# A shorter pipeline at the head of a two-layer transformer: mask summed in one go, routing five steps behind and seven deep, value weights split beside the keys

## The edit

- The linear stage starts in another order: VectorE sums all four chunks of the mask in one go, masks weight chunks 0 and 1, and takes the third tile's statistics before the last two low parts; GpSimd masks chunks 2 and 3.
- Routing starts in step 5 instead of 6 (the second normalization's statistics come one step earlier too), and is 7 steps deep instead of 9: the third normalization follows its input in the same step and is applied and transposed in the next two.
- The constants of the routing are set in step 4, one step before it starts, instead of inside its first step.
- The first two weight pieces are loaded before input tile 8, and the pieces are split from step 4 on. Pieces 16 to 23, for the values, are no longer split in the steps but beside the tasks that follow the last step, one per task, and loaded between the stores of the keys.

The number of steps falls from 31 to 28, and the first key and value task moves from step 23 to step 20.

```diff
-FIRST_ROUTED = 6
+FIRST_ROUTED = 5
 ROUTED_GAP = 0
 KV_PIECES = (KV_DOWN + 2 * KV_UP) // KV_PIECE
-FIRST_PIECE = 7
+FIRST_PIECE = 4
+HEAD_PIECES = (KV_DOWN + KV_UP) // KV_PIECE
 HEAD_FILL = 32
...
         load_next(sp)
         for t in range(4, TILES):
+            if t == 8:
+                sp.wait_ge(self.w_lo_done, KC)
+                load_piece(sp, 0)
+                load_piece(sp, 1)
             self.load_tile(sp, t)
...
         self.normalize(act, 1)
         weight(1)
+        weight(2)
         self.turned_hi(act, 1)
-        weight(2)
         weight(3)
...
         self.ln.power(pool, 0)
         self.ln.power(pool, 1)
+        pool.wait_ge(self.on_done, 1)
+        self.masked_weight(pool, 2)
+        self.masked_weight(pool, 3)
+        self.ln.power(pool, 2)
         pool.wait_ge(self.bias_loaded, 16)
     def pool_body(self, pool, i):
+        if 3 <= i < 5:
+            self.ln.power(pool, i)
         if 0 <= i - 2 < TILES:
             t = i - 2
             pool.wait_ge(self.h_done, t + 1)
             pool.tensor_tensor(tile_of(self.x, t), tile_of(self.x, t), self.bias[:, :], ALU.add).then_inc(self.xb_done, 1)
-        if 0 <= i - 5 < TILES:
-            self.ln_next.variance(pool, i - 5)
-            self.ln_next.power(pool, i - 5)
-        if 2 <= i < TILES:
+        if 5 <= i < TILES:
             self.ln.power(pool, i)
+        if 0 <= i - 4 < TILES:
+            self.ln_next.variance(pool, i - 4)
+            self.ln_next.power(pool, i - 4)
+
+    def masked_weight(self, eng, c):
+        per_chunk = HID // BLOCK
+        eng.wait_ge(self.w_loaded[c], 16)
+        blocks = self.w_raw[:, c, :].rearrange("p (n b) -> p n b", b=BLOCK)
+        on = self.block_on[:, c * per_chunk:(c + 1) * per_chunk].unsqueeze(2).to_broadcast([P, per_chunk, BLOCK])
+        eng.tensor_tensor(blocks, blocks, on, ALU.mult).then_inc(self.masked[c // 2], 1)
     def statistics(self, dve, t):
...
-            dve.wait_ge(self.w_loaded[c], 16)
-            blocks = self.w_raw[:, c, :].rearrange("p (n b) -> p n b", b=BLOCK)
-            on = self.block_on[:, c * per_chunk:(c + 1) * per_chunk].unsqueeze(2).to_broadcast([P, per_chunk, BLOCK])
-            dve.tensor_tensor(blocks, blocks, on, ALU.mult).then_inc(self.masked, 1)
+        def normalized(t):
+            self.statistics(dve, t)
+            self.ln.aggregate(dve, t)
+            self.ln.variance(dve, t)
         def weight_lo(c):
             dve.wait_ge(self.w_hi_done, c + 1)
             lo_part(dve, [w[:, c, :] for w in self.w0], self.w_raw[:, c, :]).then_inc(self.w_lo_done, 1)
-        dve.memset(self.same_block[:, :], 0.0).then_inc(self.block_zeroed, 1)
-        dve.wait_ge(self.block_zeroed, 1)
+        dve.memset(self.same_block[:, :], 0.0).then_inc(self.same_done, 1)
+        dve.wait_ge(self.same_done, 1)
         for q in range(0, P, BLOCK):
             last = dve.memset(self.same_block[q:q + BLOCK, q:q + BLOCK], 1.0)
-        last.then_inc(self.const_done, 1)
-        self.statistics(dve, 0)
-        self.ln.aggregate(dve, 0)
-        self.ln.variance(dve, 0)
-        rows(0)
-        rows(1)
-        rows(2)
-        self.turned_lo(dve, 0)
-        rows(3)
-        self.statistics(dve, 1)
-        self.ln.aggregate(dve, 1)
-        self.ln.variance(dve, 1)
+        last.then_inc(self.same_done, 1)
+        normalized(0)
+        for c in range(KC):
+            rows(c)
+        normalized(1)
         dve.wait_ge(self.blocks_done, 1)
         dve.tensor_scalar(self.block_on[:, :], self.ps_b, 0.0, None, ALU.is_gt).then_inc(self.on_done, 1)
         dve.wait_ge(self.on_done, 1)
-        weight(0)
-        weight(1)
+        self.masked_weight(dve, 0)
+        self.masked_weight(dve, 1)
+        self.turned_lo(dve, 0)
         weight_lo(0)
-        weight(2)
         weight_lo(1)
+        normalized(2)
+        weight_lo(2)
         self.turned_lo(dve, 1)
-        weight(3)
-        weight_lo(2)
         weight_lo(3)
...
             dve.wait_ge(self.xb_done, t + 1)
             dve.tensor_tensor(tile_of(self.x, t), self.ps_y[:, t % 2, :], tile_of(self.x, t), ALU.add).then_inc(self.x_done, 1)
-        if 0 <= i - 5 < TILES:
-            wait_alone(dve, self.x_done, i - 5 + 1, self.consts)
-            self.ln_next.stats(dve, self.x[:, i - 5:i - 4, :], i - 5)
-        if 2 <= i < TILES:
+        if 3 <= i < TILES:
             self.statistics(dve, i)
-        if 0 <= i - 5 < TILES:
-            self.ln_next.aggregate(dve, i - 5)
+        if 0 <= i - 4 < TILES:
+            wait_alone(dve, self.x_done, i - 4 + 1, self.consts)
+            self.ln_next.stats(dve, self.x[:, i - 4:i - 3, :], i - 4)
         if 2 <= i - 2 < TILES:
             self.turned_lo(dve, i - 2)
-        if 2 <= i < TILES:
+        if 3 <= i < TILES:
             self.ln.aggregate(dve, i)
             self.ln.variance(dve, i)
+        if 0 <= i - 4 < TILES:
+            self.ln_next.aggregate(dve, i - 4)
     def flip(self, pe, t):
...
 class RoutedBias:
-    DEPTH = 9
+    DEPTH = 7
     STEPS = TILES + ROUTED_GAP + DEPTH
...
     def set_constants(self, pool, linear):
         pool.wait_ge(linear.w_lo_done, KC)
-        pool.wait_ge(linear.ln.shift_done, FIRST_ROUTED + 1)
+        pool.wait_ge(linear.ln_next.shift_done, 1)
         pool.memset(self.weights.expert_bias[EXPERTS:P, :], 0.0).then_inc(self.zeroed, 1)
...
         eng.wait_ge(self.weights.loaded, 48)
     def pool_body(self, pool, i):
-        t = self.tile(i - 7)
+        t = self.tile(i - 6)
         if t is not None:
             if t >= 2:
                 pool.wait_ge(self.tn_done, t - 1)
             self.ln_next.apply(pool, self.h_next[:, t % 2, :], tile_of(self.x, t), t).then_inc(self.h_next_done, 1)
-        t = self.tile(i - 6)
-        if t is not None:
-            self.ln_next.variance(pool, t)
-            self.ln_next.power(pool, t)
         t = self.tile(i - 3)
         if t is not None:
             pool.wait_ge(self.inv_done, t + 1)
...
                                self.inv_total[:, t:t + 1], ALU.mult, ALU.mult).then_inc(self.scaled_factors, 1)
             pool.wait_ge(self.scaled_factors, t + 1)
             pool.tensor_scalar(self.combined[:, t % 2, 0:1], self.combined[:, t % 2, 0:1], 1.0, None, ALU.add).then_inc(self.combined_done, 1)
+        t = self.tile(i - 5)
+        if t is not None:
+            self.ln_next.variance(pool, t)
+            self.ln_next.power(pool, t)
     def act_body(self, act, i):
...
                 act.wait_ge(self.mix_done, t - 1)
             act.activation(self.chosen_t[:, t % 2, :], self.ps_c[:, 0:P], ACT.Copy).then_inc(self.ctc_done, 1)
-        t = self.tile(i - 9)
+        t = self.tile(i - 7)
         if t is not None:
...
             act.activation(self.ht[:, t % 2, :], self.ps_t, ACT.Copy).then_inc(self.ht_done, 1)
     def dve_body(self, dve, i):
-        t = self.tile(i - 6)
-        if t is not None:
-            wait_alone(dve, self.x_done, t + 1, self.ln.ready)
-            self.ln_next.stats(dve, self.x[:, t:t + 1, :], t)
-            self.ln_next.aggregate(dve, t)
         t = self.tile(i - 3)
         if t is not None:
             wait_alone(dve, self.exp_done, t + 1, self.ln.ready)
...
             if t >= 2:
                 dve.wait_ge(self.exp_done, t - 1)
             dve.tensor_tensor(self.logits[:, t % 2, :], self.ps_l[:, 0:EXPERTS], self.weights.logit_bias[:, :], ALU.add).then_inc(self.lb_done, 1)
-        t = self.tile(i - 9)
+        t = self.tile(i - 5)
+        if t is not None:
+            wait_alone(dve, self.x_done, t + 1, self.ln.ready)
+            self.ln_next.stats(dve, self.x[:, t:t + 1, :], t)
+        t = self.tile(i - 7)
         if t is not None:
             dve.wait_ge(self.hi_done, t + 1)
             lo_part(dve, self.tokens(t), self.transposed()).then_inc(self.lo_done, 1)
...
         if t is not None:
             dve.wait_ge(self.lb_done, t + 1)
             dve.tensor_reduce(self.neg_max[:, t % 2:t % 2 + 1], self.logits[:, t % 2, :], AX_X, ALU.max, negate=True).then_inc(self.max_done, 1)
+        t = self.tile(i - 5)
+        if t is not None:
+            self.ln_next.aggregate(dve, t)
     def await_turn_bank(self, pe):
...
             pe.transpose(self.ps_c[:, 0:P], self.chosen[:, t % 2, :], self.ident[:, :]).then_inc(self.ct_done, 1)
             self.in_turn_bank = (self.ctc_done, t + 1)
-        t = self.tile(i - 9)
+        t = self.tile(i - 7)
         if t is not None:
...
                     if s >= 2:
                         linear.pool_body(pool, s)
-                    if i == 0:
+                    if s == 4:
                         routed.set_constants(pool, linear)
                     routed.pool_body(pool, i)
-                    if 0 <= p < KV_PIECES:
+                    if 0 <= p < HEAD_PIECES:
                         piece_lo_part(pool, p)
+                for p in range(HEAD_PIECES, KV_PIECES):
+                    piece_lo_part(pool, p)
                 query.make(pool, 0)
```

(30 more changed lines are left out.)

## What the kernel has to compute

```python
# layer 0, "attention": a linear map whose weight is masked by blocks of 32 x 32
bm = mask.reshape(Nb, BH, Kb, BW).sum(axis=(1, 3)) > 0
w = (weight.reshape(Nb, BH, Kb, BW) * bm[:, None, :, None]).reshape(N, K)
x = x + einsum('bsk,nk->bsn', layernorm(x), w) + bias
# layer 0, "ffn": top 8 of 64 experts, each only a bias row
flat = layernorm(x).reshape(T, H)
scores = softmax(einsum('th,eh->te', flat, router_weight) + router_bias)
topk_w, topk_idx = top_k(scores, 8)
x = x + flat * topk_w.sum(-1) + einsum('te,eh->th', w_dense, expert_bias)
# layer 1: latent keys and values (Wk_down, Wv_down, Wk_up, Wv_up), causal attention, gated feed-forward
h = layernorm(x)
k, v = up(down(h))
...
```

## The kernel as it stood

| | |
|---|---|
| time, median of 3 | 1680.99 us (1680.58 to 1681.02) |
| the profiled execution | 1679.91 us, span 1678.0 us |
| TensorE matmuls, busy | 1631.0 us, 97% of the span |
| VectorE | 1164.2 us, 69% |
| ScalarE | 924.4 us, 55% |
| GpSimd | 843.8 us, 50% |

### Its profile

The page is one execution under the profiler, slowest core; times in us unless marked ns, Lnnn a source line. Parts: engine busy times, 40 slices in busy tenths (PEclk is TensorE's granted clock), DMA queues, the critical chain, the costliest instruction groups (busy, mean ns, idle before and its releaser), DMA issues. The chain is left out here.

```text
span 1678.0 us, 26468 instructions
## 1 busy us (share of the span) xinstructions
PE 1631.0 (97%) x8298; PEld 1370.3 (82%) x8298; DVE 1164.2 (69%) x2990; ACT 924.4 (55%) x2464; POOL 843.8 (50%) x1257
## 2 busy tenths in 40 slices
PE   6989999999999999999999999999999899999999
PEld 4868887788888888888888888888888788877887
DVE  6883254776776776667667767767767588787776
ACT  3764455665765665666566556657657443434432
POOL 4883003634634644544445346446446297708752
PEclk9999999999999999999999999999999999999999
DMA  5011754111111111134111111111110021113111
GB/s 170 26 29 60 274 178 145 51 63 38 51 64 38 41 51 54 46 101 163 64 40 50 63 39 51 63 39 51 64 38 26 32 76 63 39 32 113 51 51 50
DMA packets 62489, 114.98 MB, mean 69 GB/s; under 512 B 5584, under 2 KB 25040, under 8 KB 58256
## 3 DMA queue, kind: packets, MB, share of 16 engines
q1 hardware_dynamic: 62352, 113.30, 20.4%
HBM read 84.97 MB, written 28.31 MB: 68 GB/s over the span
## 5 line engine op out<-in xcount | busy, mean ns | idle before, releaser
L1854 PE MATMUL ps_q<-kv_w_hi,o_hi 128*128 128x512 f32 x512 | 203.5, 397 | 4.5 <-DVE o_lo L72 4.5
L1854 PE MATMUL ps_q<-kv_w_lo,o_hi 128*128 128x512 f32 x512 | 200.0, 391 | 0.0
L1854 PE MATMUL ps_q<-kv_w_hi,o_lo 128*128 128x512 f32 x512 | 199.7, 390 | 0.0
L72 POOL TENSOR_TENSOR kv_w_lo<-w_raw,kv_w_hi 128x512 fp32r<-128x512 f32 x128 | 163.1, 1291 | 57.3 <-ACT kv_w_hi L67 57.3
L1796 PE MATMUL ps_q<-h_hi,kv_w_hi 128*128 128x512 f32 x448 | 181.9, 406 | 3.0 <-PEq L1092 1.5
L1796 PE MATMUL ps_q<-h_lo,kv_w_hi 128*128 128x512 f32 x448 | 175.4, 392 | 0.0
L1796 PE MATMUL ps_q<-h_hi,kv_w_lo 128*128 128x512 f32 x448 | 175.0, 391 | 0.0
L67 ACT ACTIVATE kv_w_hi<-w_raw 128x512 fp32r<-128x512 f32 (+1 forms) x240 | 126.6, 566 | 64.1 <-POOL w_raw L260 62.8
L1383 POOL TENSOR_SCALAR prob<-prob,inv_sum 128x128 f32<-128x128 f32 x256 | 95.3, 372 | 103.6 <-DVE inv_sum L1601 103.3
L67 ACT ACTIVATE o_hi<-ps_o 128x512 fp32r<-128x512 f32 x128 | 76.3, 596 | 127.2 <-PE ps_o L1836 127.1
L1439 ACT ACTIVATE prob<-prob,neg_max 128x128 f32<-128x128 f32 x256 | 100.2, 392 | 83.0 <-DVE neg_max L1596 83.0
(11 more groups left out here) (236 smaller groups left out, 4868.1 us busy)
## 6 DMA issues: line engine op xcount, KB each, us to landing
w_raw<-in_wq_g SPq DMA_DIRECT2D x16, 1024.0 KB, 4.8
w_raw<-in_wo_g SPq DMA_DIRECT2D x16, 1024.0 KB, 4.7
k_raw<-k_scratch SPq DMA_DIRECT2D x32, 256.0 KB, 3.4
v_raw<-v_scratch SPq DMA_DIRECT2D x32, 256.0 KB, 3.8
f_gate_raw<-in_gate_c SPq DMA_DIRECT2D x10, 512.0 KB, 4.9
f_up_raw<-in_up_c SPq DMA_DIRECT2D x10, 512.0 KB, 3.6
f_down_raw<-in_down_c SPq DMA_DIRECT2D x10, 512.0 KB, 4.0
x<-in_x SPq DMA_DIRECT2D x16, 256.0 KB, 2.8
```

The source lines that it names most:

```text
L72: return dve.tensor_tensor(parts[LO], src, parts[HI].bitcast(F32), ALU.subtract)
L1854: done = pe.matmul(ps_q[:, half, :], o[b][i][:, half, h, :], wo[j][:, h, :], start=(h == 0 and m == 0), stop=(h == GROUP - 1 and m == 2))
```

## A guess before measuring

GpSimd's work was taken to set the first key and value product, after which TensorE is always busy. 10 us earlier start, less 4 us of moved TensorE work and 1 us of waits, gives 5 us: 1676 us, range 1670.5 to 1679.5.

## Timing with the edit

About level: a run takes 0.29% less time than it did.

The changed kernel takes 1675.97 us (median of 13 executions, 1671.93 to 1679.49) against 1680.99 us before (13 executions beside them, 1677.06 to 1684.65): a ratio of 0.9971, 95% interval 0.9959 to 0.9984, so 5.0 us or 0.29% faster. The profiled execution took 1675.97 us, its span is 1673.7 us.

What follows compares the result with a forecast made beforehand.

Steps and rivals of the forecast that it cites:

- GpSimd's work sets the start: Head, before the first key and value product: GpSimd works 41.67 to 120.26 us through 15 steps, 5.24 us each, without notable waits.
- The first product starts 10 us earlier: End of the head: the first key and value product moves from 121.5 to 111.5 us.
- 3.3 us from work that moves behind it: GpSimd in the head: one normalization with its application and two scalings fewer before the first product, about 3.3 us.
- 6.7 us from idle time: GpSimd at the beginning: 6.7 us go of shown and smaller waits; third tile's variance and first piece together cost 7.8 us.
- the wait for the first piece: GpSimd at the beginning: waits 2.32 us for the first weight piece, which the change has there earlier.
- TensorE does 4.0 us of routing behind the start: After the first product: two expert mixes at 0.86 us, two router products at 0.81 us, transposes about 0.7 us.
- Shorter distances cost 1 us of waits: Routing pipeline: shorter distances between steps may add 1 us of waits.
- The values' pieces have time beside the keys: Key tasks after the head: the values' eight weight pieces move there, where GpSimd has time.
- The counter-case: Key tasks: ScalarE waits for each late piece's load, delays key copies, TensorE lacks banks for 8 us; 1684 us.

Runs made afterwards that it cites:

- the profile at hand: First profile of the unchanged kernel before, taken before the prediction: first key and value product at 121.53 us, attention's first product at 271.61 us; median time 1680.99 us.

## Looking back

### Why the prediction was right

The kernel became 5.0 us faster (1680.99 to 1675.97 us), and 1676 us was forecast. The main cause is that the first product of the key and value weights starts earlier, since from there TensorE has only one idle gap, of 0.4 us, until attention. Two things bring it forward. With the reordered start GpSimd, whose work sets that start, waits 6.2 us less; and the shorter, earlier routing leaves less of its work ahead of that product. About half of the earlier start is kept.

The table goes by profiles without half clock in the first 60 us: the second profile of the kernel before, the changed kernel with the old start put back, and the changed kernel. The end meant is that of GpSimd's 16th weight piece; its waits are those that the timeline lists up to there, after the constants at the very start, and its work is the rest, all in us.

| kernel | GpSimd's waits | GpSimd's work | end | first key and value product | attention's first product |
|---|---|---|---|---|---|
| before, second profile | 15.8 | 101.4 | 117.15 | 118.39 | 268.39 |
| changed, old start | 15.8 | 97.0 | 112.83 | 112.79 | 267.19 |
| changed | 9.6 | 100.4 | 109.94 | 110.39 | 264.53 |

From the first row to the second everything but the start changes: 5.6 us at the first product, 1.2 us at attention's. From the second to the third only the start does: 2.4 and 2.7 us. Together 8.0 and 3.9 us. The medians, 1681.09, 1678.68 and 1675.97 us, give 2.4 us for the rest and 2.7 us for the start. The whole, 5.0 us with an interval of 2.7 to 6.9 us, agrees with both.

- *GpSimd's work sets the start.* Right, and shown. In the full steps of the changed kernel GpSimd has no wait, and the step stays at 6.84 us while VectorE's busy time falls from 6.68 to 5.20 us. With 1.2 us of GpSimd's work per tile left out (the bias added to one column only) the full steps shrank from 6.83 to 5.88 us, the first product came 5.52 us earlier, and the kernel took 1668.25 us. It is a narrow bound: VectorE is busy 9.6 of 10 us, and TensorE without a gap, once GpSimd is relieved.
- *The first product starts 10 us earlier, 3.3 us from work that moves behind it and 6.7 us from idle time.* It came 8.0 us earlier than in the second profile of the kernel before, and 11.1 us earlier than in the profile at hand. The 6.7 us of idle time was near the 6.2 us of the table. Against the profile at hand 10.2 us of waits went, because that profile, with its two stretches of half clock, had 4.0 us more of them; the wait for the first piece, which the prediction took for the kernel's own at 2.32 us, was 0.72 us when the clock stayed at its full level. The term that failed is the 3.3 us of work. The work that it names did move (one normalization and its application, two scalings), but the sum has no term for the two maskings that GpSimd took over from VectorE, 2.50 us, and its two small operations on the third tile's factors grew by 0.9 us. So GpSimd's work ahead of the product shrank by 1.0 us only (by 0.1 us against the profile at hand). Another 0.8 us came from the time between the last piece and the product, which fell from 1.24 to 0.45 us.
- *TensorE does 4.0 us of routing behind the start that it did in idle time before.* Right: 4.06 us in the pair of first profiles, 4.1 us against the second, and 4.09 us when only the depth of nine was put back (first product 6.32 us later, attention 2.23 us, 1677.47 us).
- *Shorter distances cost 1 us of waits.* They did not; behind the first product TensorE waits 0.4 us for a low part of the routing, as before, and GpSimd has one new wait, of 0.46 us, just ahead of it. This and the missing maskings offset each other in part: the forecast's 10 - 4 - 1 = 5 us is 8.0 - 4.1 = 3.9 us in one pair of profiles, 7.1 us in the other and 5.0 us in the medians. That the median met it so closely is in part luck.
- *The values' pieces have time beside the keys.* Right: with these pieces back in the steps, attention started at 264.00 us. The counter-case, that ScalarE waits for each late piece and TensorE runs out of banks, was half right: ScalarE waits 0.80 to 1.16 us for six of the pieces, but TensorE, which has eight banks to go through, waits for none of its copies.

How the rest divides stays open. Put back alone, the depth of nine costs 2.2 us at attention and routing from step 6 1.1 us, more together than the 1.2 us that the rest earns in the table; by medians they cost 1.5 and -0.2 us. One profile each does not tell whether they overlap or scatter.

### What to carry to other kernels

In a software pipeline, first find the engine that works through its steps without waits; shortening the pipeline pays only by the work that leaves this engine before the point that matters, plus the waits that it loses, less what another engine, idle until then, now has to do behind it. Work that TensorE did in its idle time before that point costs its full time behind it: 6.3 us of earlier start from the depth left 2.2 us. Count also what the change puts on that engine: two maskings of 2.5 us took back most of the 3.3 us of work that moved away. Before a wait at the start is counted as a kernel's own, look at the granted clock beside it, and take a second profile when the expected gain is a few microseconds.

### What the runs showed of the hardware

- Executions of this one kernel spread by more than the change is worth, and the granted clock goes with it. Among the 13 executions of the changed kernel the two with a mean clock of 1.000 took 1671.93 and 1673.23 us, the two with 0.995 took 1678.77 and 1679.13 us. From attention's first product to the end, which no experiment touches except through its operands, the eight profiles took between 1406.4 and 1409.7 us. The half clock was met after TensorE had stood still, such as the 2.73 us before the feed-forward, in some executions and not in others at the same place (there in six of the eight profiles). The Trainium skill, TensorE: Matmul & The Clock Gate, section "What's actually happening", says that "the default state is throttled, and activity releases the throttle", and calls the number of slow matmuls run-variable; the two profiles of the unchanged kernel agree, with a granted clock of 0.66 and 1.00 from 20 to 25 us and attention's start at 271.61 and 268.39 us.
- VectorE's subtraction on 128 x 64 elements, 0.20 us alone, took 1.34 us beside a GpSimd addition that ran from 38.28 to 39.57 us, and ended with it. VectorE's and then GpSimd's timeline of the changed kernel:

```profile
38.31 1.34 DVE L911 TENSOR_TENSOR r_chosen<-r_exp,r_rest 128x64 f32<-128x64 f32 x1
...
79.25 0.20 DVE L911 TENSOR_TENSOR r_chosen<-r_exp,r_rest 128x64 f32<-128x64 f32 x1
```

```profile
38.28 1.29 POOL L643 TENSOR_TENSOR x<-x,bias 128x512 f32<-128x512 f32 x1
```

  Both operations read two operands from SBUF. The Trainium skill, SBUF — State Buffer, section "SBUF: two separate sides", describes an exclusive lock on a pair of ports that VectorE and GpSimd share: of a VectorE operation with two SBUF inputs and a GpSimd operation that reads SBUF, the one that starts first holds it for the whole instruction. This trace agrees, with 1.34 us beside 0.20 us. The same shows where the change put maskings on GpSimd (two from 10.38 us, 2.50 us): VectorE's two low parts beside them took 2.54 us together, and with the old start, without that company, 0.69 us each.
